# Waits for clears and table read-back moved out of the setup stage of a graph network kernel

### What does this kernel compute?

```python
h = jnp.maximum(_layernorm(x, axis=-1), 0.0)
x = x + _L0_gnn_ref(h, edge_index_t, edge_attr_64, 50000, ...)
h = jnp.maximum(_layernorm(x, axis=-1), 0.0)
x = x + _L1_gnn_ref(h, src, dst)          # x + segment_sum(h[src], dst)
# in _L0_gnn_ref:
node_emb = _mlp(node_features, ...); edge_emb = _mlp(edge_features, ...)
for l in range(2):
    m_fwd = _mlp(concat[h_s, edge_emb, h_d]); m_bwd = _mlp(concat[h_d, edge_emb, h_s])
    node_emb = _mlp(node_emb.at[dst].add(m_fwd).at[src].add(m_bwd), ...)
```

### What does the change do?

Setup's two waits are taken out. SP no longer waits for the clears and ScalarE no longer reads the tables back in setup; the tiles and semaphores that are still in use after the stage move to the whole program's scope. GpSimd waits for all clears ahead of its first scatter in the dense stage. SP waits for the table writes and reads the tables back in the dense stage, behind its third x load, and waits for that read-back at the stage's end.

```diff
@@ setup_phase
-        wide = q.sb("wide", [P, UNR * REC])
+        wide = g["wide"]
...
-        pr_f, pr_i = q.sb("pr_f", [P, 7, PAIRS]), q.sb("pr_i", [P, 2, PAIRS], I32)
-        sp_f = q.sb("sp_f", [P, 12, COLS])
+        pr_f, pr_i, sp_f, sp_i = g["pr_f"], g["pr_i"], g["sp_f"], g["sp_i"]
...
             with sp.Fori(TMIN, turns) as k:
                 clear(k)
-            sp.wait_ge(he_zeroed, turns * 16)
-            sp.nop(nofuse=True)
...
             for name, frm in tables:
                 act.dma_start(tabs[name].rearrange("(p c) -> p c", p=P), frm).then_inc(tables_out, 16)
-            act.wait_ge(tables_out, 16 + 16 * len(tables))
-            act.nop(nofuse=True)
-            for name, frm in tables:
-                if name in ("skeep", "pkeep"):
-                    act.dma_start(g[name][:, :].bitcast(I32), tabs[name].partition_broadcast(P)).then_inc(tables_out, 16)
-                else:
-                    act.dma_start(g[name][0:1, :], tabs[name].rearrange("(a n) -> a n", a=1)).then_inc(tables_out, 16)
-            act.wait_ge(tables_out, 16 + 32 * len(tables))
-            act.nop(nofuse=True)
@@ dense_phase, SP
             load_x(0, 1)
             load_ea(0, 1, True)
             load_x(1, 0)
+            names = ("stab", "sdst", "sslot", "sblock", "skeep", "ptab", "pkeep")
+            sp.wait_ge(g["tables_out"], 16 + 16 * len(names))
+            sp.nop(nofuse=True)
+            for name in names:
+                if name in ("skeep", "pkeep"):
+                    sp.dma_start(g[name][:, :].bitcast(I32), tabs[name].partition_broadcast(P)).then_inc(g["tables_out"], 16)
+                else:
+                    sp.dma_start(g[name][0:1, :], tabs[name].rearrange("(a n) -> a n", a=1)).then_inc(g["tables_out"], 16)
             body(0, True)
...
             store(turns_n - 1, 1)
+            sp.wait_ge(g["tables_out"], 16 + 32 * len(names))
+            sp.nop(nofuse=True)
@@ dense_phase, GpSimd
+            cleared = pool.value_load(g["turns"][0:1, 0:1], min_val=TMIN + 1, max_val=TMAX // UNR)
+            pool.wait_ge(g["he_zeroed"], cleared * 16)
             turns(pool, body)
```

More of the change, by code:

```diff
@@ L93, in setup_phase @@
         work_i = q.sb("work_i", [P, 6, NS], I32)
-        pr_f, pr_i = q.sb("pr_f", [P, 7, PAIRS]), q.sb("pr_i", [P, 2, PAIRS], I32)
-        sp_f = q.sb("sp_f", [P, 12, COLS])
+        pr_f, pr_i, sp_f, sp_i = g["pr_f"], g["pr_i"], g["sp_f"], g["sp_i"]
         ccol = q.sb("ccol", [P, 2])
-        sp_i = q.sb("sp_i", [P, 6, COLS], I32)
         off, off_i = q.sb("off", [P, 2, 2]), q.sb("off_i", [P, 3, 2], I32)
         spare = q.sb("spare", [P, 6, NS])
-        span_iota, tables_done, tables_out = q.sem("span_iota"), q.sem("tables_done"), q.sem("tables_out")
+        span_iota, tables_done, tables_out = q.sem("span_iota"), q.sem("tables_done"), g["tables_out"]
         tps = q.ps("tps", [P, 4, P])
@@ L111, in setup_phase @@
         onehot_done, hist_added = q.sem("onehot_done"), q.sem("hist_added")
-        zero_done, count_done, he_zeroed = q.sem("zero_done"), q.sem("count_done"), q.sem("he_zeroed")
+        zero_done, count_done, he_zeroed = q.sem("zero_done"), q.sem("count_done"), g["he_zeroed"]
         tail = NP - N
@@ L438, in _, with dense_phase @@
             dve.wait_ge(tables_done, 1)
-def dense_phase(nc, w, g, he, t_tab):
+def dense_phase(nc, w, g, he, t_tab, tabs):
     with ExitStack() as ctx:
@@ L1474, in gnn_program @@
             "pbias": q.sb("pbias", [P, 2]),
+            "wide": q.sb("wide", [P, UNR * REC]), "tables_out": q.sem("tables_out"), "he_zeroed": q.sem("he_zeroed"),
+            "pr_f": q.sb("pr_f", [P, 7, PAIRS]), "pr_i": q.sb("pr_i", [P, 2, PAIRS], I32),
+            "sp_f": q.sb("sp_f", [P, 12, COLS]), "sp_i": q.sb("sp_i", [P, 6, COLS], I32),
             "ident": q.sb("ident", [P, P]), "identb": q.sb("identb", [P, P], BF16), "onesb": q.sb("onesb", [P, P], BF16), "zwide2": q.sb("zwide2", [P, 2 * P]),
@@ L1489, in gnn_program @@
         setup_phase(nc, w, g, he, xh_tab, tabs)
-        dense_phase(nc, w, g, he, t0)
+        dense_phase(nc, w, g, he, t0, tabs)
         flow_phase(nc, g, he, 0, t0, t1)
```

### Where does the old version spend its time?

The page is one execution under the profiler, slowest core; times in us unless marked ns, Lnnn a source line. Parts: engine busy times, 40 slices in busy tenths (PEclk is TensorE's granted clock), DMA queues, the critical chain, the costliest instruction groups (busy, mean ns, idle before and its releaser), DMA issues. The chain is left out here.

```text
span 5833.4 us, 148634 instructions
## 1 busy us (share of the span) xinstructions
PE 4358.3 (75%) x27793; PEld 3390.9 (58%) x27794; DVE 3436.6 (59%) x11598; ACT 2234.6 (38%) x6540; POOL 3343.1 (57%) x3447
## 2 busy tenths in 40 slices
PE   8437777678887999999999788888898200467666
PEld 2113333334444888888888788888888200355555
DVE  8925455557775666666655555555565788433333
ACT  0024344446664555555555444444444444000000
POOL 0014444446666777777777677777777100466666
PEclk9767788889998999999999999999999655555666
DMA  9963333335555888888777667776666677555555
GB/s 384 426 205 124 122 126 135 125 135 185 186 186 173 229 233 230 227 234 234 232 232 227 168 183 179 178 182 181 181 184 182 202 246 248 150 137 133 135 136 134
DMA packets 1120453, 1127.25 MB, mean 193 GB/s; under 512 B 201546, under 2 KB 994356, under 8 KB 1112074
## 3 DMA queue, kind: packets, MB, share of 16 engines
q1 hardware_dynamic: 883658, 757.42, 41.7%
q0 software_dynamic: 122112, 277.60, 18.5%
q10 hardware_dynamic: 114640, 91.77, 4.9%
HBM read 581.47 MB, written 545.84 MB: 193 GB/s over the span
## 5 line engine op out<-in xcount | busy, mean ns | idle before, releaser
L974 POOL DMA_INDIRECT l_nbr<-t,l_rec x2080 | 2025.1, 974 | 668.9 <-issue 577.4
L1359 POOL DMA_INDIRECT sp_nbr<-h_tab,sp_meta x560 | 530.1, 947 | 737.8 <-DMA sp_meta<-he 596.3
L823 POOL DMA_INDIRECT he<-rec_d,pos x392 | 392.9, 1002 | 952.2 <-ACT rec_s L626 858.7
L1420 PE MATMUL sp_ps<-sp_xh,ident 128*128 x1120 | 389.6, 447 | 688.0 <-DMA sp_nbr<-h_tab,sp_meta 575.4
L996 DVE TENSOR_TENSOR l_nbr<-l_nbr,l_rec 128x256 f32<-128x256 f32 x1040 | 440.3, 424 | 775.2 <-DMA l_nbr<-t,l_rec 774.3
L1060 PE MATMUL l_s_ps<-l_oh,l_msg 128*128 128x128 f32 x4160 | 663.2, 282 | 131.2 <-ACT l_msg L1116 128.0
L1420 PEld LDWEIGHTS sp_ps<-sp_xh,ident 128*128 128x128 f32 x1120 | 262.0, 290 | 795.5 <-issue 793.9
L1116 ACT ACTIVATE l_msg<-l_pre 128x256 f32<-128x256 f32 x1040 | 435.4, 419 | 708.4 <-DVE l_pre L1005 681.1
L1050 PE MATMUL l_pre_ps<-l_own,l_oht 128*128 128x128 f32 x4160 | 694.5, 290 | 4.0 <-DMA l_own<-t 4.0
L1060 PEld LDWEIGHTS l_s_ps<-l_oh,l_msg 128*128 128x128 f32 x4160 | 549.3, 192 | 175.1 <-ACT l_msg L1116 170.4
L1016 DVE SCALAR_TENSOR_TENSOR l_acc<-l_acc,pkeep,l_s_ps 128x256 f32<-128x256 f32 x1038 | 495.5, 477 | 128.9 <-PE l_s_ps L1062 95.2
(11 more groups left out here) (248 smaller groups left out, 8816.5 us busy)
## 6 DMA issues: line engine op xcount, KB each, us to landing
l_rec<-he SPq DMA_DIRECT2D x520, 264.0 KB
he<-wide SPq DMA_DIRECT2D x65, 2080.0 KB, 49.2
l_own<-t SPq DMA_DIRECT2D x1040, 128.0 KB
t<-l_res SPq DMA_DIRECT2D x520, 192.0 KB
t<-t_sb SPq DMA_DIRECT2D x98, 768.0 KB, 8.2
sp_xh<-xh_tab SPq DMA_DIRECT2D x71, 512.0 KB
out<-sp_acc ACTq DMA_DIRECT2D x544, 64.0 KB
l_nbr<-t,l_rec POOLq DMA_INDIRECT x2080
```

The source lines that it names most:

```text
L823: pool.indirect_dma_start(he[:, :], bass.IndirectOffsetOnAxis(ap=pos[s][:, to + t:to + t + 1], axis=0), rec[s][:, t, :], None).then_inc(ou ...
L974: pool.indirect_dma_start(nbr[:, c, :], None, t_in[0:NP, :].rearrange("r (a f) -> (r a) f", f=P), bass.IndirectOffsetOnAxis(ap=rec[:, c, m ...
L1359: pool.indirect_dma_start(nbr[:, j, :], None, h_tab[:, :], bass.IndirectOffsetOnAxis(ap=meta[:, j, 3:4].bitcast(I32), axis=0)).then_inc(nb ...
L1420: nc.tensor.matmul(bank(j), g["ident"][:, :], xh[:, bass.ds(slot, 1), :].rearrange("p a f -> p (a f)"), start=True, stop=False)
```

### How fast was the old version?

| | us |
|---|---|
| median of three runs | 5838.76 |
| the profiled execution | 5835.23 |
| its span in the trace | 5833.4 |
| TensorE busy | 4358.3 (75%) |
| VectorE busy | 3436.6 (59%) |
| GpSimd busy | 3343.1 (57%) |
| ScalarE busy | 2234.6 (38%) |
| clears of `he` issued, from | 16.02 |
| first x load issued | 367.80 |
| first scatter | 396.60 |

### What was predicted before the run?

The prediction took the clears' traffic, not an engine, to bound the kernel where the change acts. Its terms, 4 + 9 - 1, gave about 12 us, carried to the end: 5826 us, range 5809 to 5840.

### Did it help?

About level: a run takes 0.48% less time than it did.

The kernel ended at 5808.28 us, median of 8 runs (5788.7 to 5828.42), against 5836.06 us of the kernel before (8 runs): a ratio of 0.9952, 95% interval 0.9933 to 0.9970, about 28 us less. Two further comparisons, each with its own runs of the kernel before, gave 0.9960 (0.9946 to 0.9975) and 0.9977 (0.9962 to 0.9991). The forecast was 5826 us.

The account below looks back on a forecast made before the run.

Parts of the forecast that it names:

- 12 us are gained at the head: Start of the dense stage: 4 us from the x load, 9 from the next links, less 1 for table reads.
- carried through the dense stage to the end: From the first scatter on: the gain of about 12 us at the head lasts to the kernel's end.
- The other way in the forecast to 5809 us: Near side, border of setup and dense stage: if loads pass the clears, scatters begin at 367, 30 us earlier.
- The removed wait of 64.8 us: SP's wait for the clears at setup's end: x load lands about 366 us instead of 370.5, some 4 us gained.
- The next links: Dense stage's head: third x load's slot free at 374.4 and edge loads out earlier, 5 to 9 us more.
- The table reads: SP's queue in the dense stage: 1 MB ahead of the fourth x load, which has slack, costing 0 to 3 us.

### Why was the prediction wrong?

**The main cause was not in the forecast.** The measured gain comes from where the later stages' tiles lie, which the diff changed beside the waits. With all waits kept and only the tiles 17,504 bytes higher, the kernel took 5804.58 us in one group of runs and 5809.49 us in another, ratios of 0.9946 and 0.9968. With the waits removed and every tile of the later stages at its old address, the ratio was 0.9995 (0.9981 to 1.0009). Averaged over the traces, the move shortens the second flow stage by about 6.5 us and the last stage by about 8 us; the first flow stage and the norm stage are as before. That is some 14 of the 20 us; no stage was shown to hold the rest. The forecast's step that 12 us are gained at the head and are then "carried through the dense stage to the end" took every later stage as unchanged, and had no term for the tiles that the diff moves. This is the step that failed, by a term of some 20 us.

**The other way in the forecast to 5809 us did not happen.** It was to come from loads that pass the clears, with scatters 30 us earlier. The measured 5808.28 lies beside that number by luck: the first scatter came 6.1 us earlier.

**The removed wait of 64.8 us was worth only a few us.** This part of the forecast held. It said that the clears' traffic and not the wait bounds this place, and that an x load issued earlier would land as the clears drain, near 366 us. Its first use began at 367.64 us, after an issue at 302.78. The Trainium skill says on its page "DMA: Bandwidth & Descriptors", under "Two DMAs through the same engine are not ordered", that descriptors of one queue on one engine start in order. The trace agrees: the load that was issued 65 us earlier was of use 2.9 us earlier.

**The next links were mis-sized.** The forecast had the third tile's statistics near 373 us and the first scatter near 385, a gain of 12 us. They came at 377.37 and 390.52, a gain of 6.1 us. The forecast looked only at when the third x load could land. But VectorE runs the third tile's statistics behind the second tile's reciprocal, and that waited 5.76 us for a square root on ScalarE, which stands in ScalarE's order behind the first tile's copies and rectifications and their waits for TensorE. With the loads early, this chain between ScalarE and VectorE set the time. The table reads, allowed 0 to 3 us, were issued at 372.09 to 374.4 and delayed nothing that the trace shows.

**Whether those 6 us reach the end is not settled.** In five traces with the waits removed the first scatter starts 6.5 us earlier on average than in six with them. But the dense stage, from its first to its last scatter, differs by up to 15 us from one trace to the next whatever was changed (1448.8 to 1463.5 us). The spread lies in its first 500 scatters, up to about 1430 us: until about 1300 us the granted clock of TensorE jumps between its two levels, 1.2 and 2.4 GHz, every 3 to 27 us. The last 284 scatters, nearly all at 2.4 GHz, took 420 to 421 us in each of the eleven traces. The whole stage averages 1457.3 us in seven traces with its own tiles moved and 1461.0 in the four others, which is inside this spread. The interval of the kernel with the waits removed and nothing moved allows anything from 11 us faster to 5 us slower, so 6 us fits in it.

**How the address acts is not settled either.** The second flow stage is paced by GpSimd, whose 1040 gathers stand nearly back to back. Most take 945 ns, but 153 to 178 took over 1.0 us in the five traces with this stage's tiles at their old places, and 108 to 161 in the six with them moved. The long gathers fall on VectorE's work: in the kernel before, which had 172 of them, 79% overlapped VectorE's addition of two SBUF tiles, against 50% of the others. The Trainium skill's "GPSIMD Engine Reference", under "Key points", says that GpSimd shares its SBUF interfaces with VectorE and contends with VectorE instructions that have two SBUF inputs. The overlap agrees, but the addition that reads PSUM shows the same share (79% against 49%), so the trace does not prove that this is the way. With the move, fewer of the long gathers overlap VectorE's accumulation into `l_acc`: 78 to 83% of them in the five traces, 55 to 79% in the six, against 53 to 58% of the short ones. In the last stage, from the kernel before to the change, GpSimd waits 4.3 us less for the records that SP's loads bring and 5.1 us less for matmuls. SP's own reads of its table of words took 283 to 307 ns (median of a trace) with the last stage's tiles at their old places and 273 to 278 ns with them moved. It was 278 ns also where only the flow stages' and the last stage's own tiles had moved and the table had not, so it is no matter of the table's own address. A shift of 32 bytes left both stages at their old length.

**What contradicts.** With the waits removed and the dense stage's tiles moved but not the later ones, the ratio was 0.9955 (0.9938 to 0.9972), though the waits alone gave 0.9995 and the dense stage's move alone 0.9998. All its 7 runs (5800.18 to 5815.49 us) were faster than the fastest of the 18 runs of the kernel before beside them (5817.63), and its trace had the shortest dense stage of all, 1448.8 us. Those three kernels ran on three chips. Whether the two changes help each other in the dense stage, or the chip matters, was not told apart. With the tiles of the flow stages and of the last stage moved and all others in place, the ratio was 0.9990 (0.9977 to 1.0004), less than with every tile moved; a part of the gain may hang on the whole program's tiles, which no run moved alone. On one chip, with the same runs of the kernel before, stand only the waits with nothing moved (0.9995), the places alone (0.9968) and the whole change (0.9977); the statement on the main cause rests on these and on the places alone on another chip (0.9946).

### What carries over to other kernels?

A wait at the end of a stage is worth only what the work behind it can gain without it: loads put on the same queue behind 65 clears came 2.9 us earlier, not 65. A diff that moves a tile to a wider scope moves all tiles allocated behind it, and that alone was worth 20 us of 5830 here. When a small change brings more than its path can explain, make one kernel that has only the new addresses and one that has only the new order, and time both on one chip.

### What did the runs show of the hardware?

- The same tiles 17,504 bytes higher in each partition made GpSimd's 1040 gathers of the second flow stage about 7 us shorter in sum (1008.8 to 1012.9 us in five traces with that stage's tiles at their old places, 999.0 to 1009.0 us in six with them moved), and those of the first flow stage no different (1007.6 to 1012.5 against 1004.7 to 1012.7 us).
- Behind the clears on SP's queue, issuing is what takes the time: one x load took 18.70 us to issue right behind the last clear, and the next one, issued at 361.58 us, 0.40 us.
- The clears end raggedly: in the kernel before, the core's DMAs moved 425 to 434 GB/s between 341 and 356 us, and SP's queue then only 20 packets, 0.27 MB, in the last 8.6 us before the stage's end.
